# An attention and mixture-of-experts layer: its attention stage in eight slots of one score pair, twelve weight folds behind it

## The chip, the cores and the metric

The kernel runs on one core of a Trainium2 chip. The metric is the device time of one execution in microseconds (us). The core has five engines with queues of their own, each worked off in order: PE (matrix products, with its weight loads shown as PEld), DVE (vector work), ACT (activations), POOL (general work and indirect transfers) and SP (transfers). Engines wait for each other by counters only.

## The reference

Eight batches of 256 rows and 128 columns run through attention with 16 heads of 8 columns, then through eight experts, of which each row takes the two with the largest distance to their centroids. Layer norms have no learned scale.

```python
att = softmax(einsum('blhd,bmhd->blmh', q, k) * scale, axis=2)
opt = einsum('blmh,blhd->blhd', att, v)   # sums over m: the weights of a row sum up, v stays its own
x = x + layernorm(opt @ w_out.T + b_out)  # q, k, v from layernorm(x)
xs = layernorm(x)
d2 = sum(xs*xs) + sum(c*c) - 2 * xs @ c.T
w, sel = top_k(sqrt(max(d2, 1e-12)), 2);  w = softmax(w)
out = sum_e we[:, e] * ((silu(xs @ Wg[e] + bg[e]) * (xs @ W1[e] + b1[e])) @ W2[e] + b2[e])
x = x + layernorm(out)
```

## The kernel before

Each batch has two tiles (T = 2) of 128 rows. A stage `s` computes the scores of batch s: 16 units (NU) of one PSUM bank each, a unit holding 128 rows by two heads by 256 columns. For a unit PE makes two products of 32 rows (L363; fp32, so two instructions each), DVE takes the row maxima (`row_max`, L697), ACT the exponentials with their row sums (`exps`, L549). Units lie in six banks in turn. `score_quad` issues four units in two pairs; a pair uses two of the four groups of 32 rows in the array, the next pair the other two, and waits for `exp_done` of the units that used its banks before.

The remaining work of other batches stands between the units, at places written out by hand: `stage` of PE, ACT, DVE and POOL. In stage s the batch s-1 gets its weighted values (`weight_values`), their transposes and output product (`transpose_opt`, `project_out`, L377 and L378), the layer norms and the residual (`attn_stats`, `add_attn`, `mid_stats`, `norm_mid`, L742); the roots of the norms are taken on POOL (`ln_root`, L963). Batch s-2 gets its routing: centroid products (L392), the two largest (`route`), their positions (`positions`, L403 to L406), then four indirect transfers of rows on POOL (`send_rows`, L974). Batch s+1 gets its normalised input, transposes and q, k products (L342). So there are NB + 2 = 10 stages, the last two with no scores.

Beside this, 16 folds (`fold`, L418) subtract the last column from the expert weights: one product each, copied out by ACT (L565) and DVE (L801) in turn. Four stand in stage 0, two in each of the next six, all in `bank_b`, which the post-processing shares.

The experts follow: 39 tiles of 128 rows, whose expert and row come from a table that DVE computes; each tile is two products (L483), a gate (ACT L625, DVE L901), transposes (L491), the second product (L500) and an indirect transfer of the result (POOL L1031) from one of eight buffers. The first tile's load waits for all row transfers and for the table. At the end the two results of each row are weighted, normalised and added.

## Time and profile before

| | us |
|---|---|
| median of three runs (lowest, highest) | 389.25 (388.93, 390.67) |
| the profiled execution | 389.05 |
| its span, first to last instruction | 387.2 |
| PE busy | 259.9 (67%) |
| DVE busy | 199.0 (51%) |
| ACT busy | 197.3 (51%) |
| POOL busy | 111.2 (29%) |
| mean granted PE clock | 0.703 |

The busy shares are means over stretches with different limits, so they do not tell the limit of a stage. To read it, one takes one stage by itself: the table of busy time by stretches, then the chain of waits followed back from the last instruction, then the timeline of the engine on which that chain stands. Lengths of PE's instructions include a pipelined end that the next instruction covers, so the time from one start to the next start is what an instruction costs in a row of them.

### The profile page before, as it was taken

What the parts mean: (1) busy time and instruction counts of PE and PEld (TensorE: products, weight loads), DVE (VectorE), ACT (ScalarE), POOL (GpSimd) and SP (SyncE); (2) the same over time, 40 slices, a digit from 0 to 9 for tenths busy, and PEclk for the clock granted to TensorE, in tenths of its full rate; (3) what the DMA queues carried; (4) which work ended last, traced back from release to release, by engine and by line L of the source; (5) the groups of instructions that cost most, each with busy time, mean ns of one, the idle gap of its engine ahead of it and who ended that gap; (6) DMA issues with size and microseconds to landing.
All of it is one profiled execution on the core that took longest, in us unless ns stands there. A gap on an engine that the chain in (4) does not pass through costs nothing.

```text
span 387.2 us, 5400 instructions
## 1 busy us (share of the span) xinstructions
PE 259.9 (67%) x1345; PEld 177.3 (46%) x1345; DVE 199.0 (51%) x692; ACT 197.3 (51%) x737; POOL 111.2 (29%) x135
## 2 busy tenths in 40 slices
PE   2697975876776857958958451049999999996000
PEld 1453643533534525625526241027777777775000
DVE  3353763765856765567647652604443444442380
ACT  1487585785685775766758530113333333332362
POOL 4100010150240431411401524622334444445152
PEclk9999995555655555555555555559999999999555
DMA  5999984220000000000000000020111211210712
GB/s 137 335 278 276 275 192 93 4 29 0 10 22 0 15 17 0 29 0 2 29 0 3 28 3 25 29 57 18 51 50 49 61 51 51 62 44 10 215 40 71
DMA packets 45845, 25.73 MB, mean 66 GB/s; under 512 B 8621, under 2 KB 44648, under 8 KB 45816
## 3 DMA queue, kind: packets, MB, share of 16 engines
q1 hardware_dynamic: 43254, 21.12, 23.2%
q0 software_dynamic: 2272, 4.27, 3.3%
q8 instruction: 12, 0.20, 0.2%
q14 instruction: 17, 0.14, 0.1%
q10 hardware_dynamic: 290, 0.00, 0.0%
HBM read 10.81 MB, written 15.03 MB: 67 GB/s over the span
## 4 chain that ended last, share of the span: by engine, by line
PE 39%; DVE 24%; issue 10%; ACT 10%; POOL 9%; DMA 4%; SPq 1%; POOLq 1%; DVEq 0%; ACTq 0%
PE psum L483 13%; DVE neg_max L697 10%; PE psum L363 7%; POOL xs L974 6%; PE psum L500 6%; ACT psum L549 6%; PE psum L491 3%; PE psum L418 3%; PE psum L392 2%; PE psum L330 2%; POOL rstd_attn L963 1%; DVE rows L742 1%; PE psum L476 1%; DMA y_in<-ys 1%; ACT q_head L540 1%
## 5 line engine op out<-in xcount | busy, mean ns | idle before, releaser
L549 ACT ACTIVATE psum<-psum,neg_max 128x256 f32<-128x256 f32 x256 | 115.8, 460 | 50.3 <-DVE neg_max L697 48.7
L697 DVE TENSOR_REDUCE neg_max<-psum 128x2 f32<-128x512 f32 x128 | 83.5, 683 | 37.9 <-PE psum L363 37.9
L363 PE MATMUL psum<-k_all,q_head 32*128 32x256 f32 x512 | 77.5, 651 | 5.0 <-ACT psum L549 3.2
L363 PEld LDWEIGHTS psum<-k_all,q_head 32*128 32x128 f32 x512 | 48.9, 311 | 22.6 <-ACT psum L549 12.4
L483 PE MATMUL psum<-w_gu,xtT 128*128 x156 | 54.4, 472 | 4.8 <-DVE h_sb L901 3.4
L1031 POOL DMA_INDIRECT ys<-y_rows,xt x39 | 37.9, 971 | 65.8 <-ACT y_rows L630 63.0
L549 ACT ACTIVATION_READ_ACCUMULATOR psum<-psum,neg_max 128x1 f32 x256 | 55.7, 218 | 0.0
L901 DVE TENSOR_TENSOR h_sb<-psum,silu 128x342 f32<-128x342 f32 x39 | 20.1, 515 | 66.1 <-ACT silu L625 66.1
L974 POOL DMA_INDIRECT xs<-rows,pos_u x32 | 31.7, 990 | 37.4 <-DVE pos_u L797 30.1
L625 ACT ACTIVATE silu<-psum 128x342 f32<-128x342 f32 x39 | 17.8, 456 | 43.5 <-PE psum L483 43.5
L483 PEld LDWEIGHTS psum<-w_gu,xtT 128*128 128x128 f32 x156 | 27.5, 197 | 15.3 <-issue 8.0
L418 PE MATMUL psum<-w_raw,drop 128*128 128x342 f32 x32 | 23.3, 830 | 16.7 <-ACT w_gu L565 15.1
L500 PE MATMUL psum<-w_sb,hT 114*128 (+1 forms) x234 | 32.7, 275 | 0.6 <-ACT y_rows L630 0.6
L981 POOL TENSOR_TENSOR dist<-top,root_pow 128x4 f32<-128x4 f32 x8 | 8.1, 1006 | 84.1 <-DVE top L766 84.1
L500 PEld LDWEIGHTS psum<-w_sb,hT 114*128 114x128 f32 (+1 forms) x234 | 29.2, 191 | 1.0 <-issue 1.0
L330 PE MATMUL psum<-ident,rows 128*128 128x128 f32 x16 | 5.5, 448 | 28.3 <-DVE rows L742 28.3
L907 DVE COPY hT<-psum 114x384 f32<-114x384 f32 x39 | 21.4, 548 | 0.2 <-PE psum L491 0.2
L418 PEld LDWEIGHTS psum<-w_raw,drop 128*128 128x128 f32 x32 | 7.8, 303 | 29.7 <-issue 19.6
L630 ACT ACTIVATE y_rows<-psum 128x128 f32<-128x128 f32 x39 | 10.8, 277 | 20.5 <-PE psum L500 20.5
L491 PE MATMUL psum<-ident,h_sb 128*114 128x128 f32 x117 | 19.2, 273 | 0.1
L342 PE MATMUL psum<-xnT,wqkv 128*128 128x256 f32 x32 | 15.6, 639 | 5.3 <-ACT xnT L532 5.3
L476 PE MATMUL psum<-ident,xt 128*128 128x128 f32 x39 | 11.1, 285 | 11.2 <-DMA xt<-xs 10.7
(141 smaller groups left out, 315.0 us busy)
## 6 DMA issues: line engine op xcount, KB each, us to landing
xs<-pad_rows SPq DMA_DIRECT2D x1, 9042.0 KB, 39.6
xt<-xs SPq DMA_DIRECT2D x39, 66.0 KB, 1.8
y_in<-ys SPq DMA_DIRECT2D x8, 256.0 KB, 4.9
w_raw<-in_wg SPq DMA_DIRECT2D x1, 1368.0 KB, 7.3
w_raw<-in_w SPq DMA_DIRECT2D x1, 1368.0 KB, 10.5
w_sb<-in_w SPq DMA_DIRECT2D x1, 1368.0 KB
x_all<-in_x SPq DMA_DIRECT2D x8, 128.0 KB, 6.7
out<-out_sb SPq DMA_DIRECT2D x8, 128.0 KB, 1.9
```

Of the source, the lines that this page charges most:

```text
L363: last = nc.tensor.matmul(score_bank(s, G * q + g)[:, n * L:(n + 1) * L], q_head[group, s % 2, 2 * jp + n, t * 128:(t + 1) * 128], k_all[g ...
L418: nc.tensor.matmul(bank_b[:, 0:H], drop[:, :], w_raw[:, f % 2, f // 2, :], start=True, stop=True)\
L483: last = nc.tensor.matmul(bank_gu(i, m), xtT[:, i % 3, :], w_gu[:, m, bass.ds(e, 1), :], start=True, stop=True)
L491: last = nc.tensor.transpose(psum[0:HP, 5 + i % 2, c * 128:(c + 1) * 128], h_sb[:, i % 2, c * HP:(c + 1) * HP], ident[:, :])
L500: last = nc.tensor.matmul(psum[:, 7, 0:D], hT[0:k, i % 2, c, :], w2_sb[0:k, bass.ds(e, 1), c, :], start=(c == 0), stop=(c == HC - 1))
L549: last = nc.scalar.activation(scores, scores, ACT.Exp, bias=neg_max[:, s % 2, u, n:n + 1], accum_out=row_sum[:, s % 2, at:at + 1])
L625: nc.scalar.activation(silu[:, i % 2, :], psum[:, 2 * (i % 2), 0:H], ACT.Silu).then_inc(silu_done, 1)
L697: nc.vector.tensor_reduce(neg_max[:, s % 2, u, :], score_bank(s, u).rearrange("p (n m) -> p n m", n=2), AX.X, ALU.max, negate=True).then_i ...
L901: nc.vector.tensor_tensor(h_sb[:, i % 2, :], psum[:, 2 * (i % 2) + 1, 0:H], silu[:, i % 2, :], ALU.mult)\
L907: nc.vector.tensor_copy(hT[0:HP, i % 2, :, :], psum[0:HP, 5 + i % 2, 0:HC * 128].rearrange("p (c s) -> p c s", c=HC))\
L974: nc.gpsimd.indirect_dma_start(xs[:, :], bass.IndirectOffsetOnAxis(ap=pos_u[:, b, k, t:t + 1], axis=0), rows[:, T * b + t, k, :], None, bo ...
L1031: nc.gpsimd.indirect_dma_start(ys[:, :], bass.IndirectOffsetOnAxis(ap=xt[:, i % XBUF, D:D + 1].bitcast(u32), axis=0), y_rows[:, i % XBUF, ...
```

## The change

A stage now has eight slots (`PAIRS`) of one score pair. PE's and DVE's slot p work on the pair two ahead of the one whose exponentials ACT takes in that slot. All post-processing of batch s-1, its routing and its row transfers too, stand in stage s, so there are eight stages and one drain. Centroid products, positions and the last counts share `bank_b`; the centroids' squares enter through a folded row of `cent_w`, and the largest two are taken from PSUM. The positions count earlier picks directly, with one small product for each earlier tile. The distances and their root are taken during the first expert tiles, the weights behind the last tile. POOL normalises the input from batch 2 on (`norm_input`) and copies the second half of `rows`. Four folds stay in stage 0; twelve stand in the drain, in the six score banks, and ACT alone copies them out.

```diff
-            def score_quad(s, q):
-
-                if q == 0:
+            def score_pair(n):
+
+                s, p = n // PAIRS, n % PAIRS
+                t, jp, side = p // 4, p // 2 % 2, p % 2
+                if p == 0:
                     pe.wait_ge(qk_ready, (G + 1) * (s + 1))
-                t, jp = q // 2, q % 2
-                for pair in range(2):
-                    need(pe, exp_done, NU * s + G * q + 2 * pair + 2 - SCORE_BANKS)
-                    for n in range(2):
-                        for g in (2 * pair, 2 * pair + 1):
-                            group = slice(32 * g, 32 * g + 32)
-                            last = nc.tensor.matmul(score_bank(s, G * q + g)[:, n * L:(n + 1) * L],
-                                                    q_head[group, s % 2, 2 * jp + n, t * 128:(t + 1) * 128],
-                                                    k_all[group, s % 2, :], start=True, stop=True)
-                    last.then_inc(scores_ready, 1)
+                need(pe, exp_done, 2 * n + 2 - SCORE_BANKS)
+                for half in range(2):
+                    for i in range(2):
+                        g = 2 * side + i
+                        group = slice(32 * g, 32 * g + 32)
+                        last = nc.tensor.matmul(pair_banks(n)[:, i, half * L:(half + 1) * L],
+                                                q_head[group, s % 2, 2 * jp + half, t * 128:(t + 1) * 128],
+                                                k_all[group, s % 2, :], start=True, stop=True)
+                last.then_inc(scores_ready, 1)
...
-            def stage(s):
-                has_scores, post, routed, pre = s < NB, 0 <= s - 1 < NB, 0 <= s - 2 < NB, s + 1 < NB
-                for q in range(4):
-                    if has_scores:
-                        score_quad(s, q)
-                    if q == 0 and post:
-                        project_v(s - 1)
-                    if q == 0 and routed:
-                        centroid_dots(s - 2)
-                    if q == 1:
-                        if post:
-                            transpose_opt(s - 1)
-                        if routed:
-                            positions(s - 2)
-                        if post:
-                            project_out(s - 1)
-                    if q == 2 and pre:
+                need(pe, folded, f)
+                fold(f, bank_b)
+
+            def late_folds(first, end):
+                for f in range(first, end):
+                    need(pe, folded_act, f - EARLY - SCORE_BANKS + 1)
+                    fold(f, psum[:, (f - EARLY) % SCORE_BANKS, :])
+
+            def slot(s, p):
+                n = PAIRS * s + p + 2
+                if n < PAIRS * NB:
+                    score_pair(n)
+                if p == 0:
+                    if s >= 1:
+                        transpose_opt(s - 1)
+                    if s + 1 < NB:
                         transpose_xn(s + 1)
-                        project_qk(s + 1)
-                    if q == 3:
-                        for f in range(folds_to(s - 1), folds_to(s)):
-                            fold(s, f)
-                        if post:
-                            transpose_x2(s - 1)
+                if p == 1 and s >= 1:
+                    project_out(s - 1)
+                if p == 2 and s + 1 < NB:
+                    project_qk(s + 1)
+                if p == 5 and s >= 1:
+                    transpose_x2(s - 1)
+                if p == 6:
+                    if s >= 1:
+                        centroid_dots(s - 1)
+                    project_v(s)
+                if p == 7 and s >= 1:
+                    positions(s - 1)
+                if s == 0 and 3 <= p < 3 + EARLY:
+                    early_fold(p - 3)
...
+            score_pair(0)
+            score_pair(1)
...
+            transpose_opt(NB - 1)
+            pe.wait_ge(exp_done, NU * NB)
+            late_folds(EARLY, EARLY + 1)
+            project_out(NB - 1)
+            late_folds(EARLY + 1, EARLY + 5)
+            transpose_x2(NB - 1)
+            late_folds(EARLY + 5, EARLY + 6)
+            centroid_dots(NB - 1)
+            late_folds(EARLY + 6, EARLY + 7)
+            positions(NB - 1)
+            late_folds(EARLY + 7, NF)
...
-            def stage(s):
-                has_scores, post, routed, pre = s < NB, 0 <= s - 1 < NB, 0 <= s - 2 < NB, s + 1 < NB
-                if has_scores and s >= 2:
+                nc.scalar.activation(x2T[0:KEEP, :], bank_b[0:KEEP, 0:L], ACT.Copy).then_inc(x2T_ready, 1)
+
+            def late_folds(first, end):
+                for f in range(first, end):
+                    act.wait_ge(fold_ps, f + 1)
+                    nc.scalar.activation(w_gu[0:KEEP, f % 2, f // 2, :],
+                                         psum[0:KEEP, (f - EARLY) % SCORE_BANKS, 0:H], ACT.Copy).then_inc(folded_act, 1)
+
+            def slot(s, p):
+                if p == 0 and s >= 2:
                     act.wait_ge(att_w_done, s - 1)
-                for u in range(NU):
-                    if has_scores:
-                        exps(s, u)
-                    if u == 0 and routed:
-                        evacuate_x2T(s - 2)
-                    if u == 3 and post:
-                        evacuate_optT(s - 1)
-                    if u == 6 and pre:
-                        evacuate_xnT(s + 1)
-                    if u == 9 and pre:
-                        evacuate_k(s + 1)
-                        evacuate_q(s + 1, 0)
-                    if u == 10 and pre:
-                        evacuate_q(s + 1, 1)
-                        evacuate_q(s + 1, 2)
-                    if u == 11 and pre:
+                exps(PAIRS * s + p, 0)
+                if p == 1 and s >= 1:
+                    evacuate_optT(s - 1)
+                exps(PAIRS * s + p, 1)
+                if p == 1 and s + 1 < NB:
+                    evacuate_xnT(s + 1)
+                if p == 3 and s + 1 < NB:
+                    evacuate_k(s + 1)
+                    evacuate_q(s + 1, 0)
+                if p == 4 and s + 1 < NB:
+                    evacuate_q(s + 1, 1)
+                    evacuate_q(s + 1, 2)
+                if p == 5:
+                    if s + 1 < NB:
                         evacuate_q(s + 1, 3)
-                    if u in (12, 14):
-                        f = folds_to(s - 1) + u - 12
-                        if f < folds_to(s):
-                            evacuate_fold(f)
+                    if s >= 1:
+                        evacuate_x2T(s - 1)
...
-            def stage(s):
-                has_scores, post, routed, pre = s < NB, 0 <= s - 1 < NB, 0 <= s - 2 < NB, s + 1 < NB
-                for u in range(NU):
-                    if has_scores:
-                        row_max(s, u)
-                    if u == 2 and post:
-                        weight_values(s - 1)
-                    if u == 3 and routed:
-                        route(s - 2)
-                    if u == 4 and routed:
-                        pick_experts(s - 2)
-                    if u == 6 and pre:
-                        norm_input(s + 1)
-                    if u == 7 and routed:
-                        take_positions(s - 2)
-                    if u == 8 and post:
-                        attn_stats(s - 1)
-                    if u == 10 and post:
-                        add_attn(s - 1)
-                    if u == 11 and post:
-                        mid_stats(s - 1)
-                    if u == 12 and s + 2 < NB:
-                        input_stats(s + 2)
-                    if u in (13, 15):
-                        f = folds_to(s - 1) + u - 12
-                        if f < folds_to(s):
-                            evacuate_fold(f)
-                    if u == 15 and post:
-                        norm_mid(s - 1)
+            def slot(s, p):
+                post = s >= 1
+                if p == 0 and post:
+                    weight_values(s - 1)
+                if p == 2 and post:
+                    attn_stats(s - 1)
+                if p == 3 and post:
+                    add_attn(s - 1)
+                    mid_stats(s - 1)
+                if p == 4 and post:
+                    norm_mid(s - 1)
+                if p == 6 and post:
+                    route(s - 1)
+                if p == 7 and post:
+                    pick_experts(s - 1)
+                if s == 0 and 4 <= p < 4 + EARLY:
+                    early_fold(p - 4)
+                n = PAIRS * s + p + 2
+                if n < PAIRS * NB:
+                    row_max(n)
+                if p == 1 and s + 2 < NB:
+                    input_stats(s + 2)
+                if p == 7 and post:
+                    take_positions(s - 1)
...
+            def copy_rows(b):
+                pool.wait_ge(x2_ready, b + 1)
                 two = slice(T * b, T * b + T)
-                nc.gpsimd.tensor_tensor(dist[:, two, :], top[:, two, 0:2],
-                                        root_pow[:, 0:2 * T].rearrange("p (t k) -> p t k", t=T), ALU.pow)\
-                    .then_inc(dist_ready, 1)
+                nc.gpsimd.tensor_copy(rows[:, two, 1, 0:D], rows[:, two, 0, 0:D]).then_inc(rows_ready, 1)
...
             def stage(s):
-                if 0 <= s - 2 < NB:
-                    distances(s - 2)
-                    send_rows(s - 2)
-                if 0 <= s - 1 < NB:
+                if s >= 1:
                     ln_root("attn", s - 1)
                     ln_root("mid", s - 1)
+                    copy_rows(s - 1)
                 if s + 2 < NB:
                     ln_root("in", s + 2)
+                    norm_input(s + 2)
+                if s >= 1:
+                    send_rows(s - 1)
```

PE in one middle stage; `q_head` rows are scores (two for each instruction shown in the trace), `xn`, `opt` and `rows` are transposes, `w_raw` are folds. Before the change:

```order
L363 MATMUL psum<-k_all,q_head 128x256 x8
L330 MATMUL psum<-ident,xn 128x128 x2
L342 MATMUL psum<-xnT,wqkv 128x256 x2
L363 MATMUL psum<-k_all,q_head 128x256 x8
L418 MATMUL psum<-w_raw,drop 128x342 x2
L330 MATMUL psum<-ident,rows 128x128 x2
L363 MATMUL psum<-k_all,q_head 128x256 x8
L349 MATMUL psum<-wqkv,xnT 128x128 x2
L392 MATMUL psum<-cent_m,x2T 128x8 x2
```

Eight score products stood in a row there, four heads at a time, with folds and transposes between two of these bursts. The same place of PE now:

```order
L356 MATMUL psum<-k_all,q_head 128x256 x4
L332 MATMUL psum<-xnT,wqkv 128x256 x2
L356 MATMUL psum<-k_all,q_head 128x256 x12
L321 MATMUL psum<-ident,rows 128x128 x2
L356 MATMUL psum<-k_all,q_head 128x256 x4
L383 MATMUL psum<-cent_w,x2T 128x8 x2
L341 MATMUL psum<-wqkv,xnT 128x128 x2
L356 MATMUL psum<-k_all,q_head 128x256 x4
```

Four score products stand in a row now, twelve in one place behind the q and k products, and the folds are gone from here.

PE in the drain, for the last batch, from the end of its output product (L378 before, L373 now) to its positions. Before the change:

```order
L378 MATMUL psum<-bo_sb,ident 128x128
L330 MATMUL psum<-ident,rows 128x128 x2
L392 MATMUL psum<-cent_m,x2T 128x8 x2
L403 MATMUL psum<-both,before_b 128x8
L406 MATMUL psum<-counts,ones_b 128x8
```

Transposes and centroid products followed the output product directly. PE at this place now:

```order
L373 MATMUL psum<-bo_sb,ident 128x128
L405 MATMUL psum<-w_raw,drop 128x342 x4
L321 MATMUL psum<-ident,rows 128x128 x2
L405 MATMUL psum<-w_raw,drop 128x342
L383 MATMUL psum<-cent_w,x2T 128x8 x2
L405 MATMUL psum<-w_raw,drop 128x342
L392 MATMUL psum<-both,before_b 128x8
```

Six folds moved between these pieces; one more stands ahead of the output product and five behind the positions.

POOL in one middle stage; `xs<-rows` are the row transfers. Before the change:

```order
L981 TENSOR_TENSOR dist<-top,root_pow 128x4
L974 DMA xs<-rows,pos_u 17536x132 x4
L963 TENSOR_TENSOR rstd_attn<-var_eps_attn,rsqrt_pow 128x2
L963 TENSOR_TENSOR rstd_mid<-var_eps_mid,rsqrt_pow 128x2
L963 TENSOR_TENSOR rstd_in<-var_eps_in,rsqrt_pow 128x2
```

The root of the distances and the transfers came first, the roots of the norms behind them. POOL's stage now:

```order
L982 TENSOR_TENSOR rstd_attn<-var_eps_attn,rsqrt_pow 128x2
L982 TENSOR_TENSOR rstd_mid<-var_eps_mid,rsqrt_pow 128x2
L1001 COPY rows<-rows 128x2x128
L982 TENSOR_TENSOR rstd_in<-var_eps_in,rsqrt_pow 128x2
L1008 TENSOR_SCALAR xn<-x_all,mean_var_in,rstd_in 128x128 x2
L994 DMA xs<-rows,pos_u 17536x132 x4
```

The transfers moved from the head of the stage's work to its end, and the input's normalisation and the copy of the rows stand ahead of them.

## Rows read from the trace of the kernel before

**Rows 1.** Table by stretches: span, then busy us of each engine (instructions), PEclk, DMA.
```profile
146.09:173.37 27.28, 20.20 (x100) 12.50 (x99) 17.70 (x65) 18.56 (x73) 7.07 (x8) 0.50 0.03 10
...
225.00:251.83 26.83, 6.49 (x33) 4.76 (x32) 13.35 (x76) 2.61 (x6) 12.54 (x14) 0.50 0.06 20
```

**Rows 2.** Chain of waits in one stage: start, length in us, engine, name, line.
```profile
141.48 1.49 PE psum L418 x2
...
143.51 1.19 DVE neg_max L697 x2
...
145.47 0.69 PE psum L330 x2
```

**Rows 3.** Timeline of PE in the same stage: start, length, line, operands, count, idle before.
```profile
146.09 2.10 PE L363 MATMUL psum<-k_all,q_head 32*128 32x256 f32 x16
148.12 1.22 PE L349 MATMUL psum<-wqkv,xnT 128*128 128x128 f32 x4
...
155.08 0.77 PE L377 MATMUL psum<-wo_sb,optT 128*128 128x128 f32 x2
...
157.06 2.10 PE L363 MATMUL psum<-k_all,q_head 32*128 32x256 f32 x16
...
160.26 2.07 PE L342 MATMUL psum<-xnT,wqkv 128*128 128x256 f32 x4 [0.47 <-ACT xnT L532]
162.26 2.81 PE L363 MATMUL psum<-k_all,q_head 32*128 32x256 f32 x16
```

**Rows 4.** Timeline of PE at two other places: a burst of 16, a burst of 8.
```profile
39.17 2.10 PE L363 MATMUL psum<-k_all,q_head 32*128 32x256 f32 x16
...
217.04 2.08 PE L363 MATMUL psum<-k_all,q_head 32*128 32x256 f32 x8 [1.61 <-ACT psum L549]
```

**Rows 5.** Chain of waits in the first stage: ACT's pieces.
```profile
28.70 0.27 ACT k_all L537
...
29.34 0.91 ACT psum L549 x4
30.25 0.73 ACT q_head L540 x2
```

**Rows 6.** Timeline of DVE: reciprocal and weighting of one batch's values.
```profile
43.10 0.34 DVE L703 RECIPROCAL rec_sum<-row_sum 128x32 f32<-128x32 f32 x1
...
43.70 0.42 DVE L710 TENSOR_TENSOR opt<-psum,att_w 128x256 f32<-128x256 f32 x1
```

**Rows 7.** Chain of waits in the drain.
```profile
235.54 0.75 POOL rstd_attn L963
...
236.32 0.62 DVE x_all L727 x2
...
236.96 0.49 DVE stats_mid L672 x2
...
240.76 1.03 PE psum L392 x4
...
244.69 0.18 DVE pos_u L797
...
249.55 2.28 DMA xs<-rows,pos_u
```

**Rows 8.** Groups of instructions: busy us, mean ns of one, idle before and its releaser.
```profile
L648 ACT ACTIVATE y_mix<-y_in,w_top 128x128 f32<-128x128 f32 x16 | 5.1, 389 | 8.9 <-DMA y_in<-ys 8.9
L1045 POOL TENSOR_TENSOR out_sb<-moe_n,x_all 128x512 f32<-128x512 f32 x4 | 5.1, 1270 | 3.1 <-ACT moe_n L654 3.1
...
L1025 POOL TENSOR_TENSOR w_top<-den,minus_one 128x16 f32<-128x16 f32 x1 | 2.9, 2933 | 0.1
```

**Rows 9.** Table by stretches of the granted clock.
```profile
51.03:57.86 6.83, 4.66 (x28) 2.54 (x24) 6.37 (x26) 6.24 (x26) 1.67 (x3) 1.00 0.73 162
57.86:95.40 37.54, 25.56 (x123) 15.48 (x123) 21.77 (x76) 23.63 (x95) 7.71 (x9) 0.50 0.24 33
95.41:98.81 3.40, 2.41 (x22) 1.77 (x22) 2.69 (x11) 3.30 (x15) 0.00 (x0) 1.00 0.01 2
```

More of the change, by code:

```diff
@@ L407, in positions, with fold @@
+                if b == NB - 1:
+                    for every in range(NT):
+                        nc.tensor.matmul(bank_b[:, END:END + E], ones_b[:, :], both[:, every, :],
+                                         start=(every == 0), stop=False)
+                    last = nc.tensor.matmul(bank_b[:, END:END + E], ones_b[:, :], starts_b[:, :], start=False, stop=True)
                 last.then_inc(pos_ps, 1)
-            def fold(s, f):
+            def fold(f, bank):
+                nc.tensor.matmul(bank[:, 0:H], drop[:, :], w_raw[:, f % 2, f // 2, :], start=True, stop=True)\
+                    .then_inc(fold_ps, 1)
@@ L541, in evacuate_q, with exps @@
                     .then_inc(qk_ready, 1)
[L543 to L549 removed]
+            def exps(n, i):
+                act.wait_ge(max_ready, 2 * n + i + 1)
+                s, p = n // PAIRS, n % PAIRS
+                t, jp, side = p // 4, p // 2 % 2, p % 2
+                for half in range(2):
+                    scores = pair_banks(n)[:, i, half * L:(half + 1) * L]
+                    at = t * NH + 4 * (2 * side + i) + 2 * jp + half
+                    last = nc.scalar.activation(scores, scores, ACT.Exp, bias=neg_max[:, s % 2, 2 * p + i, half:half + 1],
                                                 accum_out=row_sum[:, s % 2, at:at + 1])
@@ L609, in _ @@
                 evacuate_q(0, j)
-            for s in range(NB + 2):
-                stage(s)
-            act.wait_ge(delta_ready, 1)
-            nc.scalar.activation(e_delta[:, :], delta[:, :], ACT.Exp).then_inc(e_delta_ready, 1)
+            for s in range(NB):
+                for p in range(PAIRS):
+                    slot(s, p)
+            evacuate_optT(NB - 1)
+            late_folds(EARLY, EARLY + 5)
+            evacuate_x2T(NB - 1)
+            late_folds(EARLY + 5, NF)
             nc.scalar.preload_act_table(ACT.Silu)
@@ L641, in _ @@
                     take_y(i - 2)
+            act.wait_ge(delta_ready, 1)
+            nc.scalar.activation(e_delta[:, :], delta[:, :], ACT.Exp).then_inc(e_delta_ready, 1)
             def weight_first(g):
```

258 lines of the change are left out of this document (123 added, 135 removed).

## The prediction

> **What bounds the kernel now.** I read the table by stretches first. The program has three parts: an attention stage of some 27.3 us for each batch (146.09 to 173.37 is one of them), a drain of 26.83 us behind the last stage, and the experts [rows 1]. In a middle stage no engine is full: PE is busy for 20.20 of 27.28 us, ACT for 18.56, DVE for 17.70 [rows 1]. So latency sets the stage, and the chain of waits shows which: the two weight folds on PE, their copy on DVE, two row maxima queued in front of the layer norm's last step, the norm, the transposes of its result, and only then the next scores [rows 2]. The reader is to see that scores of batch s+1 stand behind the post-processing of batch s-1 in PE's queue. The timeline of PE shows the same stage as bursts of 16 score instructions, each for four heads, and a piece of other work behind each [rows 3].
>
> **The size of one score pair.** This decides the case. A burst of 16 instructions takes 2.10 us [rows 3]; a burst of 8, half the work, takes 2.08 us when it stands alone [rows 4]. In a full burst the two pairs lie on different groups of 32 rows and run at the same time; a pair alone leaves half the rows idle and is no faster. The next piece can start 2.0 us after its beginning, since ends overlap by some 0.07. The change issues eight single pairs with other work between most of them. The other pieces on PE, net of that overlap: two transposes 0.62 [rows 2], values 1.15, output product 1.98 (155.08 to 157.06), q and k 2.0 [rows 3], centroid products 0.95 [rows 7].
>
> **PE's stage after the change.** I number the pairs of a stage by slot, P0 to P7, and put t = 0 where P0 starts. The exps of slot p are those of a pair scored two slots earlier, and P(p) has to wait for the exps of slot p-1 (six banks, three pairs). ACT's pieces: two exps 0.91, so 1.82 for a pair; k 0.27; two q copies 0.73, so 0.36 each [rows 5]. Row maxima of one pair take DVE 1.19 [rows 2]. Division and weighting of the values take 43.10 to 44.12, 1.0 us [rows 6].
> P0 runs from 0 to 2.0. DVE finishes the earlier batch's positions at about 1.4 and the weighted values at 2.45; PE waits 0.45 for them. Four transposes (values of s-1, input of s+1, 2 x 0.62) end at 3.75, P1 at 5.75, the output product at 7.75, P2 at 9.75, q and k at 11.75. ACT has by then done the exps of slot 3 (at about 8.2) and idles 3.5 us for k: a new wait, behind which the exps of slots 4 to 7 are queued; ACT has the room. P3 and P4 follow each other with no other work between and lie on different row groups, so they run as one burst: 13.8. P5 needs slot 4's exps: k and a q copy from 11.8 to 12.45, then 1.82, so 14.3; P5 runs 14.45 to 16.45, the transposes of the norm to 17.05. P6 needs the last q copy: 14.3 + 0.73 + 1.82 + 0.36 = 17.2; it ends at 19.3, centroids and values at 21.35, P7 at 23.35, positions at 23.65, where the next P0 starts. **The stage is 23.6 us, 22.3 of it PE**; the waits are 0.45, 0.65 and 0.2. PE becomes the bound. DVE's own work falls (the folds' copies, the input's normalisation and five small routing steps leave it), and it waits for PE: the maxima of P6 stand behind route, which waits for the centroids at 20.35, and come at 21.0 to 22.2; ACT, whose slot 7 ends at 21.0, loses 0.7 there without holding up PE. Against 27.3 the gain is 3.7 in each of six stages: **22 us**.
>
> **First stage.** Four folds at 1.49 [rows 2] stand on PE among single pairs, beside v, q, k and two transposes, and P3 and P4 are parted by a fold. Walked in the same way from the same first scores, it hands over at 42.0 instead of 39.2 [rows 4]: **2.8 us lost**.
>
> **Last stage and drain.** Stage 7 has no q and k and no input to transpose, 2.6 us less on PE, and P2 and P3 form one burst; from P0 to the last exps I get 18.5 us. From there to the landing of the last row: three casts for the table at about 0.2 each, the size of the small routing steps, and the weighting 1.0; transposes 0.65 and their copy 0.35; one fold in front of the output product, 1.1 net of that copy; the product 2.0; statistics 1.0 and root 0.8; addition 0.65, statistics 1.0 and root 0.8 [rows 7]; normalisation 0.65; transposes and copy 1.15; one fold 0.9; centroids, routing and positions 4.1, as in the drain of before (240.76 to the end of the positions at 244.87): small steps fall out and 50 tiny products stand where 6 stood, about 1.3 us each way; then the four row scatters and their landing, 244.87 to 251.83, 7.0 [rows 7]. Sum 23.7. Two of the 12 folds stand in this path; the four in the middle lie beside statistics and roots (4.7 us of folds beside 4.9; without that cover they would cost 4.7), one beside route, the last five beside the scatters. Should the dense folds bring the higher clock, some parts on PE halve: 23.5. Before, the drain begins at 225.0 and the same landing is at 251.83 [rows 1, 7].
>
> **The sum.** 42.0 + 6 x 23.6 + 18.5 + 23.5 = 225.6 against 251.8: 26.2 us less. The distance steps now stand on DVE in the first tiles of the experts, where they may hold a tile: 0.5. Span 387.2 - 26.2 + 0.5 = 361.5; the profiled execution's own time is 389.05, 1.85 over its span (the median of the runs is 0.2 above it), so 363.3. For short risings of the clock in dense stretches I take off 1: **362**.
>
> **POOL.** It takes the input's normalisation (two instructions) and a copy of the rows, ahead of the scatters in its queue. No row of before has them: the bounds are nothing and 1.27 us each, the 128x512 addition [rows 8], which is nearer in size; three of them, 0 to 3.8. They run between the root at 13.5 and the positions at 25, so either end is covered, and nothing is gained, as DVE is not the bound. The scatters end about 7 us into the next stage, ahead of the root that needs POOL at 9. The one power over 128x32 lies between 2.93 (128x16) and twice that [rows 8]; it delays the first y scatters, whose eight buffers give them several tiles to catch up. ACT's exponential of the weights, with perhaps a table load, and DVE's small steps for them come after the last tile, where ACT idles 8.9 us for the y rows [rows 8]: covered.
>
> **Rivals.** *The clock rises (0.14).* Rows of before show 1.00 in the attention stages only in 51.03 to 57.86 and 95.41 to 98.81, and 0.50, which is 1.2 GHz, in the rest [rows 9]; the first rise came after an output product and a full burst without a gap. The page gives 1.00 to the first 50 us too, but the burst at 39.17 takes the 2.10 of the one at 0.50 [rows 3, 4]. With PE 94% busy the rise to 2.4 GHz may come often. Then PE needs 12 us and ACT bounds the stage: 16 x 0.91 + 2.5 of copies + 1.4 of waits = 18.5, another 5.1 per stage: 331 if it held in all six. But PE is then idle a third of the time, and before the fall at 98.81 it had worked 2.41 of 3.40 us; half the stages, 346. Single pairs, which use half the rows, speak against it. "TensorE: Matmul & The Clock Gate" in the Trainium skill, Part 1, says "the default state is throttled, and activity releases the throttle"; by that a fuller PE runs faster, and the trace agrees in its two short risings.
> *The stage does not shorten as walked (0.12).* P3 and P4 do not run together (2.0), and the maxima late behind route hold up P0 too (1.3): 26.9 us, and 3.3 x 6 = 20 us come back: 382. For it: route stands ahead of the maxima in DVE's order. Against it: pairs run together in every full burst.
> *Slower (0.06).* PE changes between 32-row and 128-row work 12 times a stage instead of 8. If each change cost x more than in the walk, the loss is 7 x 12 x x; it passes the gain of 27 from x = 0.32 us on, and at 0.35 the time is 391. Against it: the burst at 162.26 starts 0.07 before the product ahead of it ends, and the values at 148.12 start 0.07 before a burst's end [rows 3]. The Trainium skill, "TensorEngine Tiling (Array Packing)", Key Properties, says that a change of the tiling mode drains TensorE, which speaks against this change. The trace shows no gap for it, so by the rows it costs nothing beyond the walk.
>
> **How the numbers follow.** The forecast has 0.68, with its own range 354 to 371 (0.7 us per stage either way, first stage and drain 2 each, POOL nothing). With the upper half of the clock rival and the lower part of the second, 346 to 378 leaves out 2 in 10. About 0.5%, 1.9 us, is what a measurement can tell from no change: faster by that holds for all cases but the third and a far end of the second: 0.93; the same 0.02; slower 0.05.
>
> **What would show it.** Right: scores on PE as pairs of 2.08 us with one full burst behind q and k; a stage of 23 to 24 us with PE above 90% busy; ACT idle 3 us for k, DVE idle for the centroids; no fold in the middle stages; the last exps near 202 and the first expert tile near 229. Wrong: a stage of 18 to 19 with PEclk at 1.00 (the clock), of 27 with PE idle (order), or a gap at each change of the kind of work (drain).

## The result, and the profile after

The changed kernel takes 361.52 us (median of 4 runs, 360.61 to 362.25) where the kernel before takes 389.09 in the same comparison: the ratio is 0.929, 95% interval 0.925 to 0.932, 27.6 us less. The prediction was 362.0, in a range of 346 to 378. The table by stretches of the kernel after (span, busy us of each engine with its instructions, PEclk, DMA) has a middle stage, the last stage, the drain to the landing of the last row, and the rest:

```profile
64.83:88.39 23.56, 22.30 (x103) 14.41 (x100) 15.61 (x54) 17.66 (x73) 8.19 (x10) 1.00 0.30 15
...
182.60:200.85 18.25, 16.15 (x101) 11.16 (x97) 13.44 (x48) 13.84 (x58) 5.77 (x7) 0.50 0.05 15
200.85:222.40 21.55, 12.68 (x90) 8.57 (x90) 9.16 (x49) 7.52 (x15) 9.77 (x11) 0.88 0.08 26
222.40:360.40 138.00, 94.51 (x546) 72.98 (x546) 51.65 (x151) 48.44 (x151) 52.55 (x48) 0.86 0.21 58
```

Against [rows 1] the stage fell from 27.28 to 23.56 us, and PE, busy for 20.20 before, is busy for 22.30: 95%. The 1.00 of the first row is not in the lengths: the page gives 1.00 up to 120 us throughout, but a pair alone takes 2.08 us there, as it does at 0.50. In the stage from 135.50 to 159.06, whose mean is 0.57, the clock did rise for a while; that stage is 23.56 long too. The last row lands at 222.40 instead of 251.83. Behind it the program became longer: 138.0 us instead of 135.4 (387.2 - 251.83).

The timeline of PE in these two stages answers to [rows 3] (start, length, line, operands, count, idle before):

```profile
76.39 2.10 PE L356 MATMUL psum<-k_all,q_head 32*128 32x256 f32 x16
79.12 2.08 PE L356 MATMUL psum<-k_all,q_head 32*128 32x256 f32 x8 [0.62 <-ACT psum L561]
...
82.03 2.08 PE L356 MATMUL psum<-k_all,q_head 32*128 32x256 f32 x8 [0.22 <-ACT q_head L551]
...
142.74 2.08 PE L356 MATMUL psum<-k_all,q_head 32*128 32x256 f32 x8
144.75 2.08 PE L332 MATMUL psum<-xnT,wqkv 128*128 128x256 f32 x4
146.75 1.84 PE L356 MATMUL psum<-k_all,q_head 32*128 32x256 f32 x16
149.48 1.13 PE L356 MATMUL psum<-k_all,q_head 32*128 32x256 f32 x8 [0.89 <-ACT psum L561]
...
152.40 2.08 PE L356 MATMUL psum<-k_all,q_head 32*128 32x256 f32 x8 [1.41 <-ACT q_head L551]
```

In the first stage a pair alone takes 2.08, the two behind q and k run as one burst in 2.10, pair 5 waits 0.62 for a bank that ACT's exps free, and pair 6 waits 0.22 for ACT's last q copy. In the later stage the clock rises inside that burst: it takes 1.84 and pair 5 takes 1.13, but pair 6 then waits 1.41 for the same copy. The groups of the page show the new wait of ACT for k, 22.0 us over seven stages:

```profile
L548 ACT ACTIVATE k_all<-psum 128x256 f32<-128x256 f32 x8 | 3.1, 383 | 22.0 <-PE psum L332 22.0
```

### The profile page after: what moved, and what is told of

It reads as the page before. It is cut to its first block, busy times and chain, and to the rows that moved or that the text cites. A ratio compares the mean times of both kernels' runs of the same rounds, so it can differ in the third digit from the quotient of the medians.

```text
span 360.4 us, 5545 instructions
## 1 busy us (share of the span) xinstructions
PE 283.4 (79%) x1475; PEld 196.1 (54%) x1475; DVE 186.0 (52%) x612; ACT 198.1 (55%) x742; POOL 118.1 (33%) x145
## 4 chain that ended last, share of the span: by engine, by line
PE 62%; ACT 11%; DVE 11%; DMA 5%; issue 5%; POOL 2%; SPq 1%; POOLq 0%; ACTq 0%
PE psum L356 20%; PE psum L494 13%; PE psum L511 7%; ACT psum L561 7%; PE psum L332 4%; PE psum L502 3%; DVE neg_max L713 3%; ACT q_head L551 3%; PE psum L372 2%; PE psum L321 2%; PE psum L341 2%; PE psum L373 2%; PE psum L405 2%; PE psum L383 2%; PE psum L487 1%
## 5 line engine op out<-in xcount | busy, mean ns | idle before, releaser
L356 PE MATMUL psum<-k_all,q_head 32*128 32x256 f32 x512 | 109.8, 649 | 12.1 <-ACT q_head L551 6.1
L713 DVE TENSOR_REDUCE neg_max<-psum 128x2 f32<-128x512 f32 x128 | 81.4, 682 | 45.0 <-PE psum L356 44.9
L356 PEld LDWEIGHTS psum<-k_all,q_head 32*128 32x128 f32 x512 | 64.4, 312 | 42.1 <-ACT psum L561 16.5
L561 ACT ACTIVATION_READ_ACCUMULATOR psum<-psum,neg_max 128x1 f32 x256 | 61.4, 240 | 0.0
L332 PE MATMUL psum<-xnT,wqkv 128*128 128x256 f32 x32 | 16.6, 673 | 1.8 <-ACT xnT L543 1.8
L502 PEld LDWEIGHTS psum<-ident,h_sb 128*114 128x114 f32 x117 | 13.8, 134 | 5.9 <-issue 0.3
L982 POOL TENSOR_TENSOR rstd_attn<-var_eps_attn,rsqrt_pow 128x2 f32<-128x2 f32 x8 | 5.8, 724 | 33.5 <-DVE var_eps_attn L693 33.5
L632 ACT ACTIVATE xtT<-psum 127x128 f32<-127x128 f32 x39 | 10.6, 273 | 9.6 <-PE psum L487 9.6
L548 ACT ACTIVATE k_all<-psum 128x256 f32<-128x256 f32 x8 | 3.1, 383 | 22.0 <-PE psum L332 22.0
```

The source lines that it names most:

```text
L332: last = nc.tensor.matmul(bank_a[:, n * L:(n + 1) * L], wqkv[:, n, :], xnT[:, b % 2, :], start=True, stop=True)
L356: last = nc.tensor.matmul(pair_banks(n)[:, i, half * L:(half + 1) * L], q_head[group, s % 2, 2 * jp + half, t * 128:(t + 1) * 128], k_all[ ...
L502: last = nc.tensor.transpose(psum[0:HP, 5 + i % 2, c * 128:(c + 1) * 128], h_sb[:, i % 2, c * HP:(c + 1) * HP], ident[:, :])
L561: last = nc.scalar.activation(scores, scores, ACT.Exp, bias=neg_max[:, s % 2, 2 * p + i, half:half + 1], accum_out=row_sum[:, s % 2, at:at ...
L713: nc.vector.tensor_reduce(neg_max[:, s % 2, 2 * p + i, :], pair_banks(n)[:, i, :].rearrange("p (h m) -> p h m", h=2), AX.X, ALU.max, negat ...
```

## The experiments

Theory of the prediction: latency set the stage before, PE sets it after, and the order of scores against post-processing is what changed that. The rivals: one part of the change (the folds, POOL's order) makes the gain by itself; ACT or DVE is the bound after. Times are medians of 4 runs and more. Gains over the kernel before are within one comparison; differences to the changed kernel are taken from its median of 361.52, and the kernel before lies between 388.3 and 389.9 in these comparisons, so 1 us of such a difference is not clear of noise.

### What bounds the changed kernel

**a_v_twice.**

```diff
-                for t in range(T):
+                for t in [*range(T), *range(T)]:
                     last = nc.tensor.matmul(bank_a[:, t * D:(t + 1) * D], xnT[...], wqkv[:, 2, :], ...)
```

> The changed kernel with the product of the values issued twice for each batch (the second overwrites the first with the same numbers). Theory (PE sets the length of a stage, 22.3 of 23.56 us): each stage grows by the time of the second product, 1.05 us, from the second stage to the last exps, so 7 to 8.5 us in all, 369 to 370. Rival (latency, or ACT, sets the stage and PE only looks full): the second product disappears in the wait for ACT, under 3 us in all, below 364.5.

Measured: 368.55 us, 7.0 over the changed kernel. PE's timeline, the values and then the first pairs of two stages:

```profile
110.13 2.05 PE L341 MATMUL psum<-wqkv,xnT 128*128 128x128 f32 x8
...
114.56 2.08 PE L356 MATMUL psum<-k_all,q_head 32*128 32x256 f32 x8
...
138.97 2.08 PE L356 MATMUL psum<-k_all,q_head 32*128 32x256 f32 x8
```

The same product of the changed kernel:

```profile
131.82 1.20 PE L341 MATMUL psum<-wqkv,xnT 128*128 128x128 f32 x4
```

From first pair to first pair a stage is 24.41 (114.56 to 138.97), 0.85 more than 23.56. The second product costs as much: 2.05 for both, where one takes 1.20 in the changed kernel. The expectation had put it at 1.05. All of it shows in the stage, and eight times 0.85 is 6.8 of the 7.0. PE sets the stage.

**a_act_more.** Four copies into memory that nothing reads.

```diff
                 if p == 3 and s + 1 < NB:
+                    for n in range(4):
+                        nc.scalar.activation(scrap[:, 4 * s + n, :], ident[:, :], ACT.Copy)
                     evacuate_k(s + 1)
```

> The changed kernel with four more copies of 128 columns on ACT in each stage, right ahead of the copy of k, where ACT is idle for 3.2 us a stage waiting for PE; some 0.3 us each, 1.2 us a stage. Theory (ACT has that room, PE sets the stage): the time stays within 1 us of the changed kernel's 361.5. Rival (ACT is a bound with PE: PE waits 1.4 us for its last q copy and 0.9 for a bank): up to 1.2 us in each of 7 stages, 366 to 370.

Measured: 361.90. The waits of ACT for k over five stages, first of the changed kernel, then of this one (us, times, longest):

```profile
ACT k_all L548 <- PE psum L332: 16.2, 5, 3.2
```

```profile
ACT k_all L549 <- PE psum L333: 12.3, 5, 2.5
```

The wait is 0.8 shorter in a stage and the time is the same: the copies disappear in the wait. ACT has room there.

**a_xn_dve.** Slot 5 on DVE gets `norm_input(s + 2)`, POOL's stage loses it.

> The changed kernel with the normalisation of the input back on DVE, in slot 5, as the first two batches have it. Theory (DVE is busy for 15.6 of 23.6 us and waits for PE; POOL is off the chain): two instructions of some 0.3 us each disappear in DVE's idle time, 361 to 362. Rival (the relief of DVE is a part of the gain, since maxima stand behind them): 0.6 us in each of six stages, 364 to 366.

Measured: 362.08, no difference to be told. The relief of DVE is no part of the gain.

**a_k_late.** The copies of k and two q stand in slot 4 of ACT, behind its exps.

```diff
-                if p == 3 and s + 1 < NB:
+                if p == 4 and s + 1 < NB:
                     evacuate_k(s + 1)
                     evacuate_q(s + 1, 0)
-                if p == 4 and s + 1 < NB:
                     evacuate_q(s + 1, 1)
```

> The changed kernel with ACT's copies of k and of the first q one slot later, behind the exps of slot 4. In the changed kernel ACT waits 3.2 us a stage for k with these exps behind it, and PE then waits 0.9 us for a bank (exps of slot 4) and 1.4 us for the last q. Theory (PE is full but for these waits of some 1.2 to 2 us): 0.5 to 0.9 us in each of seven stages, 355 to 358. Rival (moving the copies only moves the wait to the last q copy, which pair 6 needs): 361 to 363.

Measured: 356.60, 4.9 less than the changed kernel. PE's timeline:

```profile
62.78 2.08 PE L356 MATMUL psum<-k_all,q_head 32*128 32x256 f32 x8
...
142.39 3.78 PE L356 MATMUL psum<-k_all,q_head 32*128 32x256 f32 x24
...
177.16 2.08 PE L356 MATMUL psum<-k_all,q_head 32*128 32x256 f32 x8
```

Three pairs now follow each other without a wait for a bank, and five stages, from first pair to first pair, take 114.38 (62.78 to 177.16), 22.88 each. PE was the bound in the changed kernel, but its waits for ACT were worth another 0.7 us a stage, as expected. Part of that comes with the clock: the two of the five stages whose granted clock stays at 0.50 take 23.11, the three in which it rises 22.45 to 22.91.

**a_out_late.**

```diff
-                if p == 1 and s >= 1:
+                if p == 2 and s >= 1:
                     project_out(s - 1)
...
-                if p == 2 and post:
-                    attn_stats(s - 1)
...
                     row_max(n)
...
+                if p == 2 and post:
+                    attn_stats(s - 1)
```

> The changed kernel with the output product (and its statistics on DVE) one slot later, behind the third score pair of the stage, so that the second and the third pair follow each other on PE with nothing between. Theory (a pair alone costs as much as two, but the six banks allow no more: the third pair must wait for the exps of slot 1, which end at 142.7 in the stage 135.5 to 159, 2.0 us behind the second pair's end at 140.7; the product now fills that gap): the two pairs do not run together, the gap stays empty, and q, k and all behind them come later; 0.5 to 2 us a stage lost, 365 to 376. Rival (adjacent pairs run together as P3 and P4 do, and PE is the bound): 2 us a stage gained, 346 to 350.

Measured: 351.82, 9.7 less than the changed kernel: the rival's direction and nearly its size. PE's timeline over one stage, then ACT's end of the exps of slot 1:

```profile
149.57 2.08 PE L356 MATMUL psum<-k_all,q_head 32*128 32x256 f32 x8
...
152.68 3.10 PE L356 MATMUL psum<-k_all,q_head 32*128 32x256 f32 x16
...
157.58 1.05 PE L332 MATMUL psum<-xnT,wqkv 128*128 128x256 f32 x4
...
170.84 2.08 PE L356 MATMUL psum<-k_all,q_head 32*128 32x256 f32 x8
```

```profile
153.44 0.21 ACT L561 ACTIVATION_READ_ACCUMULATOR psum<-psum,neg_max 128x1 f32 x1
```

The expectation had put the end of the exps of slot 1 too late, at 142.7; in the changed kernel they end at 139.6. Here they end 1.0 us behind the start of the second pair (153.65 against 152.68), so the third pair joins then, and both take 3.10 instead of two times 2.0. That is 1 us of the 2.3 that this stage lost (170.84 - 149.57 = 21.27). Another 1.0 lies in q and k, which take 1.05 instead of 2.08. The table by stretches has the granted clock there at 0.89 in the mean, where 1.00 is 2.4 GHz and the 0.50 ahead of it 1.2; ahead of it PE was busy for all of 6.73 us. The stage in which q and k still take 1.91, since the clock rises later, is the longest of five, 22.28 (106.07 to 128.35); the mean is 21.54.

```profile
149.57:156.30 6.73, 6.73 (x33) 4.51 (x31) 4.69 (x12) 4.96 (x21) 3.94 (x4) 0.50 0.09 30
156.30:162.30 6.00, 4.43 (x35) 3.32 (x34) 4.44 (x18) 4.90 (x20) 1.51 (x3) 0.89 0.03 11
```

### What made the gain

**b_folds_drain.** The kernel before with one part of the change: twelve folds in the drain.

```diff
-            return 0 if s < 0 else min(2 * s + 4, NF)
+            return 0 if s < 0 else 4
...
+                        if s == NB:
+                            pe.wait_ge(exp_done, NU * NB)
+                            late_folds(4, 9)
```

> The kernel before with one part of the change alone: four folds stay in the first stage, the other twelve move to the drain, onto the free score banks, and ACT copies them. Theory (the gain of 27.7 us is mostly the order of the scores, and the folds are a part of it): in the stage 146 to 173 of the kernel before, the two folds and the wait for their copy end at 170.8 and the last two maxima follow; without them these maxima end near 169.8 and the transposes start near 170.5 instead of 172.8. That is 2.3 us in each of six stages, 14 us, less some 2 us for folds that lie in the drain's path: about 377, ratio 0.96 to 0.98. Rival 1 (the folds were the whole obstacle): 20 us or more come off, ratio below 0.95. Rival 2 (the folds were covered by other waits, as the root that stands behind the scatters on POOL): within 3 us of before.

Measured: 374.39, 13.9 less than before, ratio 0.963 (0.959 to 0.967). Alone, this part gives half of the change's gain. A stage by stretches, and PE's wait at its end:

```profile
135.09:159.92 24.83, 14.47 (x96) 9.75 (x95) 17.24 (x64) 18.03 (x73) 7.08 (x8) 0.71 0.04 12
```

```profile
158.52 0.73 DVE L767 TENSOR_SCALAR rows<-x_all,mean_var_mid,rstd_mid 128x256 f32<-128x256 f32 x2
...
159.30 0.69 PE L330 MATMUL psum<-ident,rows 128*128 128x128 f32 x2 [6.54 <-ACT psum L564]
```

The scores are still in quads: in this stage PE works 14.47 us in all and idles 6.54 at its end for the norm (the trace names an exp of ACT that ended at the same time; what the transposes take is DVE's rows, ready at 159.2).

**b_roots_first.** The kernel before with POOL's order changed, one block moved; it shows what the norm waits for.

```diff
                     distances(s - 2)
-                    send_rows(s - 2)
...
                 if s + 2 < NB:
                     ln_root("in", s + 2)
+                if 0 <= s - 2 < NB:
+                    send_rows(s - 2)
```

The row behind it stands in the trace of the kernel before, on DVE, in the stage of [rows 3]: the addition waits 2.58 us for a root that POOL runs behind four scatters. The second row is the wait in the drain, 4.10 us. The third is of the view of that line: so it goes for 7 of the 8 batches, 19.4 us in all.

```profile
164.54 0.61 DVE L727 SCALAR_TENSOR_TENSOR x_all<-psum,rstd_attn,x_all 128x128 f32<-128x128 f32 x2 [2.58 <-POOL rstd_attn L963]
...
236.32 0.61 DVE L727 SCALAR_TENSOR_TENSOR x_all<-psum,rstd_attn,x_all 128x128 f32<-128x128 f32 x2 [4.10 <-POOL rstd_attn L963]
```

```profile
  POOL rstd_attn L963: 19.4, 7
```

> The kernel before with POOL's order alone changed: the four row scatters of a batch stand behind the three roots of the stage instead of ahead of them, as in the changed kernel; the folds stay in the stages. In the stage 146 to 173 of before the attention variance is ready at 160.8, its root runs only at 163.8 behind the scatters, and DVE idles 2.6 us for it with maxima behind it. Theory (the root behind the scatters is a part of the chain): 1 to 2.5 us in six stages, 6 to 15 us, 374 to 383; the folds, which wait for the last scores, keep the rest. Rival (the folds' chain alone sets the stage): within 2 us of before.

Measured: 377.07, 11.6 less than before, ratio 0.970 (0.967 to 0.974). Only half of it lies in the middle stages: five of them take 26.19 each (64.23 to 195.18) where they took 27.27 (64.31 to 200.66). The other half lies behind them, in the last stage and in the drain with its wait of 4.10.

**b_roots_folds.** The two edits together.

> The kernel before with the late folds of b_folds_drain and POOL's order of b_roots_first; scores still in quads, chain still over two stages. Theory now (with folds and scatters off the chain the stage of before, whose PE works only 14.6 us in it, shortens by 2 to 3 us more, from 24.5 to some 22): 374.4 - 6 x 2.5, some 357 to 363, as fast as the changed kernel or faster. Rival 1 (the theory of the prediction: it needs the single score pairs to get below 24 us): no more than 3 us off 374.4. Rival 2 (another wait, the norm behind all the maxima, takes its place at once): 367 to 372.

Measured: 356.98, 31.7 less than before, ratio 0.920 (0.917 to 0.924): more than the sum of the two (25.5), and 4.5 us faster than the changed kernel. Each alone leaves the other as the next wait. Five stages in one stretch, one of them by itself, and PE's wait at the end of one:

```profile
60.21:173.26 113.05, 81.31 (x477) 55.17 (x476) 85.52 (x314) 88.55 (x361) 33.68 (x38) 0.59 0.13 20
105.56:128.60 23.04, 17.22 (x97) 11.51 (x96) 17.20 (x64) 18.04 (x75) 7.16 (x9) 0.50 0.04 12
```

```profile
151.07 0.69 PE L330 MATMUL psum<-ident,rows 128*128 128x128 f32 x2 [3.79 <-DVE rows L767]
```

So quads and a chain over two stages reach 22.6 us a stage, with PE idle for 6.3 of them. The clock is not the reason: a stage whose granted clock stays at 0.50 takes 23.04. Single pairs were not needed for it.

**b_norm_early.** On top of it, DVE's norm two maxima earlier, and the statistics of a later input behind it.

```diff
-                    if u == 12 and s + 2 < NB:
+                    if u == 13 and post:
+                        norm_mid(s - 1)
+                    if u == 14 and s + 2 < NB:
                         input_stats(s + 2)
...
-                    if u == 15 and post:
-                        norm_mid(s - 1)
```

> b_roots_folds with one more step on DVE reordered: the norm of the middle layer norm stands behind the fourteenth maximum of the stage instead of behind the sixteenth, and the statistics of the input two batches on stand behind that norm instead of ahead of it. In b_roots_folds PE waits 3.5 to 4.1 us a stage for this norm, with ACT then short of scores. Theory (a stage of quads is set by this chain and not by PE, whose work there is under 15 us; ACT's 18 us is the floor): the norm comes 1.9 to 2.2 us earlier in each of seven stages, 341 to 346. Rival (ACT, or the banks that wait for its exps, is already next): less than 1 us a stage, 350 to 357.

Measured: 344.03, ratio to before 0.885 (0.881 to 0.888): it beats both kernels, the changed one by 17.5 us. PE's timeline, the transposes of the norm and the next stage's first quad:

```profile
118.82 0.69 PE L330 MATMUL psum<-ident,rows 128*128 128x128 f32 x2 [2.06 <-ACT psum L564]
119.44 3.64 PE L363 MATMUL psum<-k_all,q_head 32*128 32x256 f32 x16
```

```profile
119.44:139.94 20.50, 16.49 (x96) 11.48 (x95) 17.24 (x65) 17.66 (x75) 7.07 (x8) 0.67 0.05 15
```

The stage is 20.50. Its first quad now takes 3.64 instead of 2.10, since its second pair waits for exps: ACT, busy for 17.66 us of it, is near.

### The experts

**a_root_late.** POOL's power over 128x32 behind the scatter of tile 12.

```diff
-            pool.wait_ge(dist_step, 4)
-            nc.gpsimd.tensor_tensor(dist[:, :, :], dist_sq[:, :, :], ..., ALU.pow)...
...
             for i in range(TILES):
...
+                if i == 12:
+                    pool.wait_ge(dist_step, 4)
+                    nc.gpsimd.tensor_tensor(dist[:, :, :], dist_sq[:, :, :], ..., ALU.pow)...
```

> The changed kernel with one instruction moved: POOL's power over 128x32 (5.47 us) stands behind the thirteenth scatter of expert rows instead of ahead of the first. Theory (the power holds back the first scatters, the load of tile 8 waits for the first scatter since it takes that tile's buffer, and PE waits 2.04 us for that load): 2.0 us less than the changed kernel, 359.0 to 360.0, and no wait of PE for an expert tile's load after the first. Rival (PE's wait has another cause, the load queue or the expert weights): the wait stays and the time stays at 361 to 362.

Measured: 361.70, as the changed kernel: not the 2 us expected. In the changed kernel the power and the chain of waits behind it are:

```profile
237.45 5.47 POOL L1051 TENSOR_TENSOR dist<-dist_sq,root_pow 128x32 f32<-128x32 f32 x1 [16.37 <-DVE dist_sq L925]
243.11 1.04 POOL L1056 DMA_INDIRECT ys<-y_rows,xt  x1 [0.20 <-issue]
```

```profile
243.11 2.19 DMA ys<-y_rows,xt
...
245.47 1.75 DMA xt<-xs
```

```profile
247.26 0.33 PE L487 MATMUL psum<-ident,xt 128*128 128x128 f32 x1 [2.04 <-DMA xt<-xs]
```

and in a_root_late the chain has the same pieces 29 us later:

```profile
272.51 2.33 DMA ys<-y_rows,xt
275.00 1.84 DMA xt<-xs
```

```profile
276.89 0.33 PE L487 MATMUL psum<-ident,xt 128*128 128x128 f32 x1 [1.33 <-DMA xt<-xs]
```

The time is the one that the rival had, but the trace shows the mechanism of the theory (scatter, then load into the freed buffer, then PE). The cure was wrong: the eight buffers have as little slack in the middle as at the start.

**a_root_early.** DVE's four distance steps behind the tile table, so that the power runs before there is anything to scatter.

> The changed kernel with DVE's four steps for the distances right behind the tile table instead of in the first expert tiles, so that POOL's power over 128x32 runs while POOL waits for the first expert tile. Theory (a delay of 5.5 us anywhere among the scatters costs PE one wait for a tile's load, as a_root_late showed; with none of them delayed that wait is gone): 1.5 to 2.5 us less than the changed kernel, 359 to 360. Rival (the power slows the first tiles' loads or DVE's steps hold up the first tile): 361 or more.

Measured: 360.08 (359.84 to 360.45), 1.4 less than the changed kernel. POOL's timeline, where the first y scatter starts at 238.09 only, and PE's only wait left for a load, the first tile's:

```profile
221.21 5.49 POOL L1050 TENSOR_TENSOR dist<-dist_sq,root_pow 128x32 f32<-128x32 f32 x1
```

```profile
PE psum L487 <- DMA xt<-xs: 8.1, 1, 8.1
```

In the trace the wait went with the power. In the time the margin is small: all four runs lie under all four of the changed kernel (360.45 against 360.61), but the intervals of the ratios to before overlap (0.923 to 0.930, 0.925 to 0.932).

**a_best.** a_k_late and a_root_early together.

> The changed kernel with a_k_late and a_root_early together. Theory (the two gains lie in different parts of the program, 4.9 and 1.4 us, and add): 354.5 to 356. Rival (one hides the other): above 356.5.

Measured: 354.26, 7.3 less than the changed kernel, against 4.9 + 1.4: they add, within the noise.

## Why the prediction was right, and where it was not

- **A stage of 23.6 us, 22.3 of it PE.** Right: 23.56 and 22.30. The pieces stand where the walk put them: a pair alone 2.08, P3 and P4 as one burst, 0.62 and 0.22 of waits before P5 and P6 (it had 0.65 and 0.2), ACT idle 3.2 for k. a_v_twice shows that PE is the bound, a_act_more and a_xn_dve that the work of ACT and DVE is not. a_k_late adds that the order of ACT's work still cost 0.7 a stage.
- **The size of one pair.** Right: a_out_late, which lets two pairs overlap, gained 9.7 us, of which the overlap itself is 1.0 a stage.
- **First stage, 42.0.** It handed over at 40.47. Pair 7 of the first stage and pair 0 of the second ran as one burst, since a first stage has no positions between them; the walk had taken them apart. 1.5 us too much, of which 0.8 came back: the second stage then took 24.36, as PE waited 2.31 in it for the weighted values.

```profile
39.45 2.10 PE L356 MATMUL psum<-k_all,q_head 32*128 32x256 f32 x16
43.86 0.69 PE L321 MATMUL psum<-ident,opt 128*128 128x128 f32 x2 [2.31 <-DVE opt L726]
```

- **Last stage, 18.5; drain, 23.5.** The stage took 18.25. The drain took 21.55: from the transposes of the norm to the end of the positions the prediction had 6.15 and the trace 4.65 (210.75 to 215.40, where DVE ends pos_u), with the granted clock at 1.00. It gave the clock of the folds 0.2; by the pieces it was worth more than 1: the transposes took 0.44 instead of 0.69, the centroid products 0.61 instead of 1.03, and the two instructions of a fold 0.74 instead of 1.49.

```profile
202.32:206.22 3.90, 3.90 (x14) 3.15 (x14) 0.33 (x2) 0.84 (x2) 2.99 (x4) 0.50 0.16 52
206.22:215.40 9.18, 6.25 (x70) 4.10 (x69) 4.06 (x29) 3.12 (x7) 2.17 (x4) 1.00 0.03 8
```

- **Experts, 0.5.** They and the end cost 2.6 (138.0 against 135.4). The step that failed is "whose eight buffers give them several tiles to catch up": it counted the buffers of the y rows, but the scatter also frees the buffer of the tile's input, and PE waited 2.04 us for the load into it. The length of the power was bounded by 2.93 and 5.9; it took 5.47. What the rest of the 2.6 is was not traced.
- **The sum.** Up to the landing it was 3.2 us too long (225.6 against 222.4), behind it 2.1 too short, and 1.0 had been taken off for the clock, whose gain lay in the drain and is in the 3.2. These cancel to 0.1. That the number is so near is luck; the middle stages, the largest term, are not.
- **Rivals.** The clock did rise for 3.4 us in middle stages, behind q, k and the burst (a row of the table by stretches), but these stages stayed at 23.56: P6 waits for ACT's copy whichever way, 0.22 without the rise and 1.41 with it.

```profile
148.19:151.61 3.42, 1.91 (x18) 0.89 (x10) 2.98 (x7) 3.42 (x15) 1.31 (x3) 1.00 0.00 0
```

  "TensorE: Matmul & The Clock Gate" in the Trainium skill, Part 1, says that activity releases the throttle, and the trace agrees: PE was busy for all of the 10.03 us from 138.16 to the rise at 148.19. A busy PE did not always bring it: in a stage of a_v_twice PE was busy for 23.36 of 24.30 us (116.84 to 141.14), and the granted clock stayed at 0.50. In the changed kernel the rise gave nothing; where other work had been moved, in a_k_late and a_out_late, it did. No gap shows at a change between 32-row and 128-row work: q and k start at 144.75, 0.07 before the pair ahead of them ends, so the rule of "TensorEngine Tiling (Array Packing)" in the Trainium skill, Key Properties, that a change of mode drains TensorE has no price in these rows beyond the walk's.
- **What bounded the kernel before.** Only half right, and no number of the sum depended on it. The prediction read the chain as folds, maxima, norm, next scores, and took the order of the scores as the cure. The runs show two causes of another kind: folds in the stages (13.9 us) and POOL's root behind POOL's scatters (11.6, half of it in the middle stages), together 31.7, more than the whole change's 27.6. The prediction had the folds in its chain but did not weigh the root behind the scatters in the kernel before at all, where the wait for it is 19.4 us. The changed kernel removes it as a by-product, since its scatters come early in the next stage and the root finds POOL free:

```profile
141.45 0.97 POOL L994 DMA_INDIRECT xs<-rows,pos_u  x1 [0.30 <-issue]
143.99 0.73 POOL L982 TENSOR_TENSOR rstd_attn<-var_eps_attn,rsqrt_pow 128x2 f32<-128x2 f32 x1 [1.57 <-DVE var_eps_attn L693]
```

How much of the changed kernel's own gain each part carries isn't settled by this, as the parts were tried on the kernel before. But a stage comes from 27 to 23 us without the rebuilt order of the scores. Both causes are removed by parts of the change itself; with these two parts alone the kernel is 4.5 us faster than with the whole.

## What to carry to other kernels

A stage's walk, piece by piece with the measured length of each, predicts its time well; it doesn't tell which part of a large change earns it. Before an order is rebuilt, follow the chain through every engine's queue, the idle helper's too, and try the local moves first: here three moves, two of them parts of the rebuild, gave 45 us where the rebuild gave 28. Two causes that stand behind each other were worth more together (31.7) than the sum of each alone (25.5). When an instruction on a helper grows, ask what else its next ones release: a scatter frees the buffer that it reads from, not only the one that it sends.

## What the runs showed of the hardware

- POOL's power over 128 rows grows with the columns: 2 columns 0.72 us, 16 columns 2.93 [rows 8], 32 columns 5.47, so about 0.16 us for a column. From the first two, 5.5 could have been worked out ahead.
- POOL took 1.57 us to normalise two tiles of 128x128 and 0.39 to copy 128x256; with the normalisation back on DVE the time was the same (a_xn_dve).

```profile
150.50 0.39 POOL L1001 COPY rows<-rows 128x256 f32<-128x256 f32 x1 [2.04 <-DVE rows L755]
...
151.65 1.57 POOL L1008 TENSOR_SCALAR xn<-x_all,mean_var_in,rstd_in 128x128 f32<-128x128 f32 x2
```
- In the changed kernel the granted clock rose in the middle of stages and gave nothing (148.19 to 151.61 at 1.00, stage unchanged at 23.56); in a_out_late, where it rose already at q and k, the stage with the latest rise took 22.28 and the others 21.22 to 21.70. What a rise is worth depended on what waited last behind it.
